# Routing, dispatch, experts and combination of a capacity-limited expert layer: four stages written as one

## The edit

One stage, `slot_experts_phase`, takes the place of four. All 64 turned tiles are kept in SBUF (`rows`), turned by TensorE beside the logits and copied by ScalarE. Slots are computed group by group: VectorE finds and marks group g and then places group g - 1, and GpSimd scatters a group's rows as soon as its slots are known, all first choices before all second choices. The counts of earlier groups are summed on TensorE (`PB`) and copied by ScalarE (`carry`) instead of being added by GpSimd. The exponentials carry their sums along. All expert weights (8 MB) are loaded into SBUF in eight transfers issued at the stage's start. The experts run in eight rounds of 512 slots in place of 32 of 128. The combination handles two tiles at a time. Slots and weights of the tokens lie in the stage's own tiles.

```diff
...
+def slot_experts_phase(net):
...
+    NG = TT // 4
+    XG = E128 // 16
+    CP = TT // 2
...
+        we = sb("we", [P, E128, P])
+        rows = sb("rows", [P, TT, P])
+        LG = sb("LG", [P, 2, 4, E128])
+        M = sb("M", [P, 3, 4, E128], BF16)
+        before = sb("before", [P, 2, E128], BF16)
         best = sb("best", [P, TT, 8])
...
+        PL = psum("PL", [P, 2, S])
+        PT = psum("PT", [P, 2, S])
+        PR = psum("PR", [P, 2, S])
+        PB = psum("PB", [P, S])
+        xin = rows[:, 0:8].rearrange("p (r k) n -> p r k n", r=2)
+        xT = rows[:, 8:16].rearrange("p (r k) n -> p r (k n)", r=2)
+        y = rows[:, 16:24].rearrange("p (r k) n -> p r k n", r=2)
+        got_rows = rows[:, 24:40].rearrange("p (r t c) n -> p r t c n", r=4, t=2)
+        mix = rows[:, 40:44].rearrange("p (r t) n -> p r t n", r=2)
...
+            for k in range(XG):
+                sp.dma_start(we[:, 16 * k:16 * k + 16], d["f2_we"][16 * k:16 * k + 16].rearrange("e p n -> p e n")).then_inc(we_loaded, 16)
+            sp.wait_ge(scattered, 16 * 2 * TT)
+            def load(k):
+                if k >= 2:
+                    sp.wait_ge(x_turned, k - 1)
+                sp.dma_start(xin[:, k % 2], net.buf[4 * P * k:4 * P * (k + 1)].rearrange("(k p) n -> p k n", p=P)).then_inc(got[k % 2], 16)
+            def store(k):
+                sp.wait_ge(y_out, k + 1)
+                sp.dma_start(net.ybuf[4 * P * k:4 * P * (k + 1)].rearrange("(k p) n -> p k n", p=P), y[:, k % 2]).then_inc(stored[k % 2], 16)
+            load(0)
+            load(1)
+            for k in range(XG):
+                if k + 2 < XG:
+                    load(k + 2)
+                store(k)
         @block.tensor
         def _(pe):
+            pe.wait_ge(tables, 32)
+            def front(g):
+                if g >= 2:
+                    pe.wait_ge(lg_out, g - 1)
+                for j in range(4):
+                    mm = nc.tensor.matmul(PL[:, g % 2, j * P:(j + 1) * P], tile_of(4 * g + j), wg[:], start=True, stop=True)
+                mm.then_inc(logits, 1)
+                if g >= 2:
+                    pe.wait_ge(rowed, g - 1)
+                for j in range(4):
+                    tr = nc.tensor.transpose(PT[:, g % 2, j * P:(j + 1) * P], tile_of(4 * g + j), net.ident[:])
+                tr.then_inc(turned, 1)
+            def rank(k):
+                pe.wait_ge(hot, k + 1)
+                if k >= 2:
+                    pe.wait_ge(used, k - 1)
+                out, m = PR[:, k % 2].rearrange("p (j e) -> p j e", j=4), M[:, k % 3]
+                nc.tensor.matmul(out, tri[:], m, start=True, stop=False)
+                for lag in range(1, 4):
+                    mm = nc.tensor.matmul(out[:, lag:], ones[:], m[:, 0:4 - lag], start=False, stop=(lag == 3 and k == 0))
+                if k:
+                    pe.wait_ge(before_here, k)
+                    mm = nc.tensor.matmul(out, ones[:], before[:, k % 2].unsqueeze(1).broadcast_to([P, 4, E128]), start=False, stop=True)
+                mm.then_inc(ranks, 1)
+                if k:
+                    nc.tensor.matmul(PB[:, 0:E128], net.ident_b[:], before[:, k % 2], start=True, stop=False)
+                for j in range(4):
+                    mm = nc.tensor.matmul(PB[:, 0:E128], net.ident_b[:], m[:, j], start=(k == 0 and j == 0), stop=(j == 3))
+                mm.then_inc(summed, 1)
+            for g in range(NG + 2):
+                if g < NG:
+                    front(g)
+                if g == 0:
+                    pe.wait_ge(consts, 2)
+                if g >= 2:
+                    rank(g - 2)
+            for k in range(NG, 2 * NG):
+                rank(k)
+            def turn(k):
+                pe.wait_ge(got[k % 2], 16 * (k // 2 + 1))
+                if k >= 2:
+                    pe.wait_ge(x_here, k - 1)
+                for j in range(4):
+                    tr = nc.tensor.transpose(PT[:, k % 2, j * P:(j + 1) * P], xin[:, k % 2, j], net.ident[:])
+                tr.then_inc(x_turned, 1)
+            def expert(k):
+                pe.wait_ge(x_here, k + 1)
+                if k >= 2:
+                    pe.wait_ge(y_out, k - 1)
+                for j in range(4):
+                    for e in range(4):
+                        mm = nc.tensor.matmul(PL[32 * e:32 * e + 32, k % 2, j * P:(j + 1) * P], xT[:, k % 2, j * P + 32 * e:j * P + 32 * e + 32],
+                                              we[:, 16 * k + 4 * j + e], start=True, stop=True, tile_position=(0, 32 * e))
+                mm.then_inc(product, 1)
+            pe.wait_ge(we_loaded, 16 * XG)
+            turn(0)
+            for k in range(XG):
+                if k + 1 < XG:
+                    turn(k + 1)
+                expert(k)
+            for j in range(CP):
+                pe.wait_ge(mixed, j + 1)
+                if j >= 2:
+                    pe.wait_ge(x_added, j - 1)
+                for t in range(2):
+                    tr = nc.tensor.transpose(PT[:, j % 2, t * P:(t + 1) * P], mix[:, j % 2, t], net.ident[:])
+                tr.then_inc(c_turned, 1)
         @block.scalar
         def _(act):
+            def total(g):
+                act.wait_ge(found, g + 1)
+                for j in range(4):
+                    n = 4 * g + j
+                    ins = nc.scalar.activation(LG[:, g % 2, j], LG[:, g % 2, j], ACT.Exp, bias=nbest[:, n:n + 1], accum_out=tot[:, n:n + 1])
+                ins.then_inc(exped, 1)
+            def carry(k):
+                act.wait_ge(summed, k)
+                if k >= 2:
+                    act.wait_ge(summed, k - 1)
+                nc.scalar.activation(before[:, k % 2], PB[:, 0:E128], ACT.Copy).then_inc(before_here, 1)
+            for g in range(NG + 2):
+                if g < NG:
+                    act.wait_ge(logits, g + 1)
+                    if g >= 2:
+                        act.wait_ge(found, g - 1)
+                        act.wait_ge(exped, g - 1)
+                    nc.scalar.activation(LG[:, g % 2].rearrange("p j e -> p (j e)"), PL[:, g % 2], ACT.Copy).then_inc(lg_out, 1)
+                    act.wait_ge(turned, g + 1)
+                    nc.scalar.activation(rows[:, 4 * g:4 * g + 4].rearrange("p t n -> p (t n)"), PT[:, g % 2], ACT.Copy).then_inc(rowed, 1)
+                if 1 <= g <= NG:
+                    total(g - 1)
+                if g >= 2:
+                    carry(g - 1)
+            for k in range(NG + 1, 2 * NG):
+                carry(k)
             act.wait_ge(small_exp, 1)
             nc.scalar.activation(g2[:], g2[:], ACT.Exp).then_inc(small_done, 1)
+            for k in range(XG):
+                act.wait_ge(product, k + 1)
+                if k >= 2:
+                    act.wait_ge(stored[k % 2], 16 * (k // 2))
+                nc.scalar.activation(y[:, k % 2].rearrange("p k n -> p (k n)"), PL[:, k % 2], ACT.Copy).then_inc(y_out, 1)
         @block.gpsimd
         def _(pool):
             for c in range(2):
                 for n in range(TT):
+                    pool.wait_ge(rowed, n // 4 + 1)
+                    pool.wait_ge(slotted, c * NG + n // 4 + 1)
+                    nc.gpsimd.indirect_dma_start(
+                        out=net.buf, out_offset=bass.IndirectOffsetOnAxis(ap=slot[:, c, n:n + 1], axis=0),
+                        in_=rows[:, n], in_offset=None, bounds_check=E128 * CAP - 1, oob_is_err=False).then_inc(scattered, 16)
+            pool.wait_ge(cleared, 1)
+            for r in range(2):
+                pool.wait_ge(stored[r], 16 * (XG // 2))
+            for j in range(CP):
+                if j >= 4:
+                    pool.wait_ge(mixed, j - 3)
+                for t in range(2):
+                    for c in range(2):
+                        n = 2 * j + t
+                        nc.gpsimd.indirect_dma_start(
+                            out=got_rows[:, j % 4, t, c], out_offset=None, in_=net.ybuf,
+                            in_offset=bass.IndirectOffsetOnAxis(ap=slot[:, c, n:n + 1], axis=0),
+                            bounds_check=E128 * CAP - 1, oob_is_err=False).then_inc(gathered[j % 4], 16)
         @block.vector
...
+            def mark(k):
+                c, g = divmod(k, NG)
+                if k >= 3:
+                    dve.wait_ge(summed, k - 2)
+                nc.vector.tensor_tensor(M[:, k % 3], iota, idxf[:, 4 * g:4 * g + 4, c].unsqueeze(2).broadcast_to([P, 4, E128]), ALU.is_equal).then_inc(hot, 1)
+            def find(g):
                 t4 = slice(4 * g, 4 * g + 4)
                 dve.wait_ge(lg_out, g + 1)
+                for j in range(4):
+                    ins = nc.vector.max(best[:, 4 * g + j], LG[:, g % 2, j])
+                link(ins)
+                for j in range(4):
+                    ins = nc.vector.max_index(index[:, 4 * g + j], best[:, 4 * g + j], LG[:, g % 2, j])
+                link(ins)
+                nc.vector.tensor_scalar(nbest[:, t4], best[:, t4, 0], -1.0, None, ALU.mult).then_inc(found, 1)
```

(103 more changed lines are left out.)

194 lines of the change are left out of this document (11 added, 183 removed).

## What the kernel has to compute

```python
...
    def _L2_ffn_ref(x, wg, we):
        E = 128
        D = 128
        C = 32
        B, S, d = x.shape
        xt = x.reshape(-1, d)
        T = xt.shape[0]
        logits = xt @ wg
        gates = jax.nn.softmax(logits, axis=-1)
        e1 = jnp.argmax(gates, axis=-1)
        mask1 = jax.nn.one_hot(e1, E, dtype=logits.dtype)
        logits2 = jnp.where(mask1 > 0, -jnp.inf, logits)
        e2 = jnp.argmax(logits2, axis=-1)
        mask2 = jax.nn.one_hot(e2, E, dtype=logits.dtype)
        g1 = jnp.take_along_axis(gates, e1[:, None], 1)[:, 0]
        g2 = jnp.take_along_axis(gates, e2[:, None], 1)[:, 0]
        denom = jnp.maximum(g1 + g2, jnp.finfo(gates.dtype).eps)
        g1, g2 = (g1 / denom, g2 / denom)
        loc1 = jnp.take_along_axis(jnp.cumsum(mask1, axis=0), e1[:, None], 1)[:, 0].astype(jnp.int32) - 1
        counts1 = mask1.sum(axis=0)
        loc2 = (jnp.take_along_axis(jnp.cumsum(mask2, axis=0), e2[:, None], 1)[:, 0] + counts1[e2]).astype(jnp.int32) - 1
        v1 = (loc1 < C).astype(xt.dtype)
        v2 = (loc2 < C).astype(xt.dtype)
        idx1 = e1.astype(jnp.int32) * C + jnp.minimum(loc1, C - 1)
        idx2 = e2.astype(jnp.int32) * C + jnp.minimum(loc2, C - 1)
        buf = jnp.zeros((E * C, d), dtype=xt.dtype)
        buf = buf.at[idx1].add(xt * v1[:, None])
        buf = buf.at[idx2].add(xt * v2[:, None])
        yb = jnp.einsum('ecd,edf->ecf', buf.reshape(E, C, d), we).reshape(E * C, d)
        y = (g1 * v1)[:, None] * yb[idx1] + (g2 * v2)[:, None] * yb[idx2]
        return y.reshape(B, S, d)
...
    x = x + gb * _L2_ffn_ref(h, L2_ffn_wg, L2_ffn_we)
```

## Where the time went without the edit

| what | value |
|---|---|
| median of 3 executions | 6489.99 us (6477.23 to 6490.34) |
| the profiled execution, its own time | 6493.47 us |
| its span in the profile | 6491.6 us |
| mean granted TensorE clock, share of full speed | 0.879 |
| busy: TensorE, VectorE, ScalarE, GpSimd | 79%, 55%, 48%, 40% |
| routing, first group searched | 4419.7 us |
| dispatch, first scatter | 4570.8 us |
| experts, first load of rows | 4738.2 us |
| combination, first gather | 4821.8 us |
| next stage (normalisation), first matmul | 4992.4 us |

### Its profile

One profiled execution on the slowest core, in us unless ns is written; L12 is line 12 of the kernel. 1 busy time (PEld: TensorE's weight loads), 2 busy tenths in 40 slices (PEclk: granted clock), 3 DMA queues, 4 the chain that ended last, 5 costly groups with the idle time before them and its releaser, 6 DMA issues. The chain is left out here.

```text
span 6491.6 us, 119938 instructions
## 1 busy us (share of the span) xinstructions
PE 5146.7 (79%) x38181; PEld 2642.0 (41%) x38181; DVE 3585.1 (55%) x5738; ACT 3118.8 (48%) x6964; POOL 2607.0 (40%) x2292
## 2 busy tenths in 40 slices
PE   5989789688876999987999998673223699897994
PEld 2444234243333656643665653332111122223694
DVE  5777422576655566643666654538214788883243
ACT  1666533266663555542665652322001287784552
POOL 3333100322206777831887850005636322211735
PEclk7999999799997999998999999886555699997997
DMA  3444111233310000010000000000030233321233
GB/s 94 107 104 112 38 47 48 63 96 95 96 45 19 7 8 7 5 80 16 6 5 6 7 1 4 2 0 2 11 85 7 77 96 83 82 68 47 80 89 87
DMA packets 331184, 313.51 MB, mean 48 GB/s; under 512 B 86534, under 2 KB 260258, under 8 KB 328738
## 3 DMA queue, kind: packets, MB, share of 16 engines
q1 hardware_dynamic: 309666, 283.71, 16.3%
q0 software_dynamic: 16384, 20.69, 1.2%
q10 hardware_dynamic: 4608, 2.10, 0.1%
HBM read 172.15 MB, written 136.32 MB: 48 GB/s over the span
## 5 line engine op out<-in xcount | busy, mean ns | idle before, releaser
L716 ACT ACTIVATE a_prob<-a_PB 128x512 f32<-128x512 f32 x2304 | 1252.1, 596 | 539.9 <-PE a_PB L592 393.1
L640 PE MATMUL a_PO<-a_prob,a_V 128*32 128x256 f32 (+3 forms) x8192 | 723.5, 426 | 20.1 <-ACT a_cn L689 19.8
L824 DVE TENSOR_REDUCE a_blocks<-a_PA 128x8 f32<-128x1024 f32 x512 | 608.7, 1216 | 128.5 <-PE a_PA L592 128.1
L827 DVE TENSOR_REDUCE a_neg<-a_PA 128x2 f32<-128x1024 f32 x512 | 592.1, 1215 | 65.8 <-PE a_PA L605 65.8
L605 PE MATMUL a_PA<-a_KS,a_QS 48*128 48x512 bf16 (+3 forms) x3072 | 475.3, 348 | 166.1 <-DVE a_blocks L824 49.1
L2384 DVE TENSOR_REDUCE f1a_neg<-f1a_PA 128x2 f32<-128x384 f32 (+1 forms) x512 | 267.3, 522 | 479.6 <-PE f1a_PA L2186 467.8
L2314 POOL TENSOR_TENSOR f1a_prob<-f1a_prob,f1a_inv 128x384 f32<-128x384 f32 (+1 forms) x512 | 394.6, 773 | 318.9 <-DVE f1a_inv L2388 318.9
L622 PE MATMUL a_PB<-a_QS,a_KS 51*128 51x512 bf16 (+3 forms) x3072 | 452.3, 332 | 79.4 <-ACT a_prob L716 40.3
L2278 ACT ACTIVATE f1a_pt<-f1a_PT 128x512 f32<-128x512 f32 (+1 forms) x512 | 278.6, 544 | 363.3 <-PE f1a_PT L2195 359.4
L2271 ACT ACTIVATE f1a_prob<-f1a_PA,f1a_neg 128x192 f32<-128x192 f32 (+1 forms) x1024 | 406.3, 405 | 94.2 <-DVE f1a_neg L2384 93.6
L605 PEld LDWEIGHTS a_PA<-a_KS,a_QS 48*128 48x128 bf16 x3072 | 119.7, 95 | 706.8 <-issue 344.1
(11 more groups left out here) (438 smaller groups left out, 10384.9 us busy)
## 6 DMA issues: line engine op xcount, KB each, us to landing
a_spill<-a_qkp SPq DMA_DIRECT2D x576, 128.0 KB, 2.4
a_QS<-a_spill SPq DMA_DIRECT2D x384, 96.0 KB, 2.6
a_KS<-a_spill SPq DMA_DIRECT2D x384, 96.0 KB, 2.6
a_raw<-a_cn SPq DMA_DIRECT2D x192, 72.0 KB
f_rows<-tokens_in SPq DMA_DIRECT2D x78, 128.0 KB
tokens_out<-f_rows SPq DMA_DIRECT2D x78, 128.0 KB
tokens_in<-f1g_zero SPq DMA_DIRECT2D x9, 1024.0 KB, 14.2
a_heads<-a_raw SPq DMA_DIRECT2D x32, 256.0 KB, 3.4
```

The lines of the kernel that those rows point to most:

```text
L640: mm = nc.tensor.matmul(PO[32 * j:32 * j + 32, first:last], V[:, par, t, 8 * e + pr], prob[:, k % st.ring, e, c + first - q0:c + last - q0 ...
L716: nc.scalar.activation(prob[:, k % st.ring, e], PB[:, ring_b.slot(0, ("b", s, e))], ACT.Exp, scale=scale).then_inc(pb_used, 1)
L824: nc.vector.tensor_reduce(to, of, AX, ALU.max).then_inc(pa_used, 1)
L827: nc.vector.tensor_reduce(neg[:, t, pr], PA[:, bank:bank + 2], AX, ALU.max, negate=True).then_inc(pa_used, 1)
```

## Timing with the edit

New time over old: 0.9696, so faster.

| kernel | median, us | range, us | runs |
|---|---|---|---|
| before | 6490.16 | 6477.23 to 6493.64 | 4 |
| after | 6290.8 | 6288.69 to 6294.8 | 4 |

The changed kernel takes 0.9696 of the time of the kernel before (95% interval 0.9684 to 0.9708): 199.4 us less. The two profiled spans are 6491.6 and 6290.3 us, 201.3 us apart.

A forecast was written before the change was run, and what follows sets the result against it. Four stages in series were taken to be bound by VectorE (routing), GpSimd transfers (dispatch, combination) and loads (experts). Minus 135, minus 41 and no change sum to minus 176 us; with 4 given back, 6318 us, range 6298 to 6345.

The forecast's parts named there:

- Routing and dispatch: First search to first load of expert rows: 183 us in place of 318.5, scatters hiding behind VectorE's searches, minus 135 us.
- Scatters slowed by VectorE and weight traffic: Allowance in the merged stage: 4 us given back for scatters slowed by a busy VectorE and by weight traffic.
- The warning that a scatter could stretch to 2.6 us: Strongest way to end slower: scatters beside VectorE and 8 MB of weights stretch from 1.19 us, 180 us more, about 6500.
- Experts: Expert stretch, 83.6 us before: eight rounds of about 4 us plus 10 us for load and store, 42 us, minus 41.
- Combination: Combination after the experts: stays at 128 gathers spaced 1.31 us, 166 us, no change.
- The stages before and after are untouched, and all saved time lies on the path: Outside the changed stages: nothing moves, and all time saved within shortens the kernel, as these stages ran in series.
- the three terms of the stage: Changed stage: routing and dispatch minus 135 us, experts minus 41, combination no change; sum minus 176, before 4 given back.

## Afterwards

### Why the prediction was right in direction and short in size

The forecast was 6318 us, 172 below the time before, from 6298 to 6345. Measured were 6290.8 us, 199.4 below.

**Main cause of the outcome: four stages in series became two trains of GpSimd transfers with routing and weights hidden.** Routing took 151.1 us before the first scatter could start and takes 9.1 us now. Holding the scatters back until all slots were known gave back 113.0 of the 181.0 us that the stage gained; loading the 8.4 MB of weights after the scatters gave back 29.7. The rest is routing itself, 125.7 us in place of 151.1 when nothing overlaps it, and larger expert rounds (21 us by difference, not taken alone). A train is a row of transfers that GpSimd issues one right behind the other.

**Routing and dispatch, forecast minus 135 us: measured minus 139.5, but by two errors that cancelled.** The time from first search to first load of expert rows went from 318.5 to 179.0 us. The forecast had VectorE pace the first half, with 6 us for a group of four tiles, and scatters of 1.19 us pace the second, 96 and 76 us. Measured, the halves took 82.9 and 84.8 us. VectorE needs 5.1 us for a group and GpSimd 1.28 us for most scatters, 5.1 us for four: in the first half the two are level, with a group's slots known 1.6 us before its first scatter, and in the second, where VectorE needs 2.7 us for a group, GpSimd paces alone. The two halves make one train of 167.8 us. The 0.21 us of issue was too little: the page's line puts only a part of the gaps down to issue, and in order of time each scatter stands 0.30 us behind the last. The spacing of the kernel before (162.3 us over 127 gaps, 1.278) had it right.

**Scatters slowed by VectorE and weight traffic, 4 us set aside: measured 3, all by VectorE.** The train took 164.8 us when it ran alone and 167.8 beside routing. The difference lies in 16 scatters of 1.12 to 1.31 us that began while VectorE marked a group; weights moved away from the scatters changed none of them. The warning that a scatter could stretch to 2.6 us, for which no row was named, did not come true.

**Experts, forecast minus 41 us: measured minus 51.3.** The stretch from the first load of rows to the first gather went from 83.6 to 32.3 us. The term was priced at 4 us for a round, from transposes of 0.47 us that ran at a granted clock of 0.50, the lower of the two levels, 1.2 GHz. Here the clock is 0.75 over the stretch, transposes take 0.27 to 0.48 us and products 0.27 us at the median. They also overlap: where each takes 0.27 us, the four transposes of a round are over in 0.66 us and its products in 1.08. TensorE works 17.6 us in the stretch, 2.2 a round. The rounds follow each other by 3.07 us (ScalarE's copies, 4598.0 to 4619.5, over 7), in pairs, and between pairs TensorE waits for a load of rows (2.6 us ahead of the third). Eight rounds of 3.07 leave 7.7 us for first load and last store, where 10 were forecast.

**Combination, forecast no change: measured plus 9.6 us.** From the first gather to the next stage it went from 170.6 to 180.2 us; 8.5 of it is the spacing of the gathers, 1.306 us before and 1.372 after. One in four gathers takes 1.11 to 1.44 us and not 1.00: those that begin while VectorE weighs the gathered rows of two tiles (0.69 us, both inputs in SBUF). Each begins 0.12 to 0.45 us into the weighing and ends 0.87 us after the weighing does. The sum of the two rows (0.42 us) follows the weighing, but it is not what holds them: in the kernel before, gathers of 1.10 us end the same 0.87 us after the narrower operation that they began in, with no such sum behind it. The sum in another form of instruction did not help (mean 1066 ns), nor did taking the addition to X out of the run behind it (train 173.7 us in place of 174.3). No run made the weighing narrower.

The Trainium skill, page "SBUF — State Buffer", section "SBUF: two separate sides", in the list under its diagram, says that a VectorE operation with two SBUF inputs and a GpSimd operation that reads SBUF lock each other out, and that whichever starts first keeps the other out for its whole instruction. The trace agrees for VectorE ahead of GpSimd: the gather waits until the weighing ends, and scatters that begin during a marking (two SBUF inputs, 0.68 us) end 0.85 us after it, where scatters that begin during a product with one input in PSUM, just as wide, take their usual 0.97. The other way round the trace differs: the sum has two SBUF inputs and takes 0.42 us each time, inside a gather that is under way, so here the gather did not lock it out for its whole length.

**"The stages before and after are untouched, and all saved time lies on the path": this is the step that failed.** Together the three terms of the stage came out 9 us better than forecast (181.0 for 172), inside the range; the 20 us outside the stage carried the time past its lower end. By estimate, 6290.8 and the 14.3 us of the attention stage make 6305, inside the range. These 14.3 lie in the attention stage behind, 906.6 us before and 892.3 after with the same instructions. TensorE stood still there twice at each of four loop turns before (3.65 and 2.75 us at the first), and once after, and the instruction queue loaded 68 blocks of 16 KB in the stage before and 63 after, 10 and 9 of them between one turn and the next. It was the place of the code: with 45 idle matmuls added to the changed kernel ahead of the attention stage, by a count of instructions what was wanted to bring the loop back to its former place in a block, the stage took 906.3 us with both waits and 68 blocks; with 128 of them, a block's worth, 888.9 us with one wait and 63. The waits themselves make 10 of the 14 us (25.0 us in sum before, 14.6 after); where the rest arises is open. The other 6 (7.9 ahead, 1.8 lost behind) are of the size of the variation between executions: the expert part began anywhere from 4351.8 to 4386.8 us in eight profiles with the same code ahead of it.

The Trainium skill, page "Runtime: NRT & Kernel Launch", section "Instruction fetch mechanics", says that code is loaded in blocks of 16 KB, 256 instructions, that reading ahead is sequential, and that a taken branch to a block not at hand stalls. The trace agrees: 3.2 to 4.9 us at each turn back, and 2.3 to 3.2 us more where the loop lies so that a second block is missing.

### What to carry to other kernels

Where stages in series are bound by different engines, price the merged stage by its slowest train, and take the pace of that train from its first and last start in the kernel before: that holds every gap, where the profile's line put only 27.1 us of idle time down to issue and the gaps made 38.5. When GpSimd issues indirect transfers back to back, look at what VectorE is doing as each begins: here a wide operation on SBUF alone cost a gather 0.11 to 0.44 us. When a change adds or removes instructions of an engine ahead of a rolled loop, look at that engine's waits at the loop's turns before and after: 14 us here came from the loop's place alone, a gift that the next edit can take back (an insertion of 45 idle matmuls did). Profile an unchanged kernel twice before explaining a difference in code that was not edited; the attention stage repeated within 2 us, the stretch ahead moved by up to 35.

### What the runs showed of the hardware that was not expected

- The same loop with the same instructions took 889 to 892 us or 905 to 907 us, by the length of TensorE's code ahead of it: one or two waits at each of four turns, 63 or 68 blocks of instructions loaded.
- An indirect transfer that GpSimd issued while VectorE was weighing (two SBUF inputs, 128x512) ended 0.87 us after the weighing, 1.11 to 1.44 us long in place of 1.00; one issued during a marking (two SBUF inputs) ended 0.85 us after it, 1.12 to 1.31 us long in place of 0.97 (16 scatters). Scatters beside VectorE's searches, its reductions and its product with one input in PSUM stayed at 0.97 us.
- Weights in eight transfers of 1 MB crossed in 33.1 us beside the first scatters (DMA at 277 GB/s in all) and in 33.8 us behind the last one, and scatters were no slower for it: the first two took 1.23 and 1.31 us with the weights crossing, and 1.23 and 1.30 without.
